# A nine-phase graph network kernel: edges laid out by partition, node sums as running sums on VectorE

## The chip, the cores and the metric

The kernel runs on one core of one Trainium2 chip. The metric is the device time of one execution in microseconds, the median of three runs. Five engines work beside each other: TensorE (PE, and PEld for its weight loads), VectorE (DVE), ScalarE (ACT), GpSimd (POOL) and SyncE (SP). POOL and SP also issue the DMAs of this kernel.

## What is computed

There are 12500 nodes with 64 features and 200000 edges sorted by target node. Four layers run one after the other, each followed by a residual and a layer norm. Every layer has the same kernel inside: read a row of the source node of each edge, and sum the rows that share a target. In short:

```python
def gcn(h, W, b):                       # layers 0 and 2; four and two of these
    msg = (h @ W)[src] * (dinv[src] * dinv[dst])[:, None]
    return segment_sum(msg, dst, n) + b

def gin(h, W1, b1, gamma, beta, W2, b2):   # layer 3, three times
    agg = segment_sum(h[src] * edge_weight1, dst, n)
    z = relu(batchnorm((h + agg) @ W1 + b1, gamma, beta))
    return relu(z @ W2 + b2)

def edge_net(x):                        # layer 1; t is edge_weight
    e = concat([x[src], x[dst]], axis=1)   # the two ends of the edge
    hid = silu(e @ W1 + silu(t[:, None] * Wt + bt) + b1)
    out = hid @ W2 + b2                    # 128 wide: half for each end
    return segment_sum(concat([out[:, :64], out[:, 64:]]), concat([src, dst]), n)
```

Layers 0, 2 and 3 make nine phases, k = 0 to 8. Layer 1 stands between phase 3 and phase 4.

## The kernel before

The edges are padded to 200704 and lie in 1568 tiles of 128, edge e in tile e // 128 and partition e % 128. So the 128 edges of a tile are neighbours in the sorted order, and few targets occur in one.

A phase does the following. `make_table` on DVE writes the node table, SP stores it to HBM (`store_table`, L384). Then comes the gather stage over 98 groups of 16 tiles, two groups to a turn of a loop, with two slots (h = 0, 1) of every buffer:

- POOL (`gather_edges`, L503 to L514) waits until `idx[:, h]` is filled and issues 16 indirect DMAs, L511, one for each tile: 128 rows of 256 bytes from the table into `rows[:, h]`.
- DVE (`pick_slots`, L1356) waits until PE is done with the group before last (`group_done`), copies the group's indices into `idx[:, h]` (L1365), and makes for each tile a 128x128 one-hot matrix `pick` that says which run of equal targets each edge belongs to (L1375, with the edge weight L1372).
- PE (`sum_runs`, L701) waits for all 16 gathers of the slot and for the picks. For each tile one fp32 matmul sums the runs (L715) and a second takes out the sum of the tile's last run as a column (L717).
- ACT (`take_sums`, L932) copies the sums to `stage` (L940) and the last runs to `tile_sum` (L941). SP stores `stage` to the HBM table `partial` (L459).

A run may go on from tile to tile. So after the gather stage `carry_runs` on DVE scans `tile_sum` (L1384), PE turns the result with 16 transposes (`turn_carries`, L737), ACT copies it (L947), and POOL adds it to `partial` with 16 indirect accumulating DMAs (`add_carries`, L524). `gather_nodes` then collects one row of `partial` for each node, 98 indirect DMAs in groups of seven (L537), and DVE, PE and ACT compute the nodes' new values from them (`finish_nodes`).

Layer 1 works on 196 groups of eight tiles. For each group POOL issues eight gathers of 512-byte rows (L548) and eight indirect accumulating DMAs by source node into eight tables `by_src` (L562). The target rows of a tile are one block of 128 rows of a compacted table, loaded by SP (eight DMAs for each group) and spread to the edges by a one-hot matmul (L832). DVE makes three more kinds of one-hot matrix, adds up the argument of the activation (L1604, L1606), finds repeats of a source within a tile (`same`, `earlier`), and computes `add_idx` (L1614). Four matmuls per tile follow: sums by target, merge of equal sources, last run, and a count of the edges of each source. The order of POOL is written by hand: gather of group m + 2, then the adds of group m.

Before phase 0 a loop over 98 groups counts the edges of each target node. DVE, ACT and POOL share the one-hot factors, POOL with five instructions per group (L500), and PE multiplies them. The loop has two slots as well.

In code and profile `Tally` is a step counter: `settle()` makes DVE wait for its own last result.

## Time and profile before

| | us |
|---|---|
| median of 3 runs | 26314.63 |
| lowest and highest run | 26314.56 and 26371.84 |
| the profiled execution, first to last instruction | 30463.0 |

| engine | busy us | share of the span |
|---|---|---|
| TensorE matmul | 16909.0 | 56% |
| TensorE weight load | 14520.6 | 48% |
| VectorE | 8025.7 | 26% |
| ScalarE | 2465.7 | 8% |
| GpSimd | 19166.7 | 63% |

The profiled execution took 4148 us longer than the median of the runs. Busy time of POOL is the time in which it makes the descriptors of its DMAs. PE's durations are modelled, so that only the start of a matmul, and what other engines do when it has ended, are taken as they stand. A line of a timeline gives start, duration, engine, line of the code, operation, tiles, count, and in brackets the idle time of that engine before it with what ended it.

### The profile page before, as it was taken

The page shows a single profiled execution, that of the slowest core. Times are in us where ns is not written, and L with a number is a line of the kernel's source. Part 1 is how long each engine was busy: PE and PEld are TensorE (multiplying, and loading weights), DVE is VectorE, ACT ScalarE, POOL GpSimd, SP SyncE. Part 2 cuts the span into 40 slices and gives each one's busy share as a digit, 9 for nine tenths or more (in the row PEclk, how much of TensorE's full clock was granted, in tenths as well). Part 3 has the DMA queues.
Part 4 walks back from the last instruction along what each step waited for, and adds up shares of the span by engine and source line. Part 5 has one row for each costly group of instructions (what it writes and reads, how often), then busy time and mean ns, then how long its engine had stood idle before and what let it go on. Part 6 is the DMA issues. An engine that isn't in the chain of part 4 may idle for free.

```text
span 30463.0 us, 269461 instructions
## 1 busy us (share of the span) xinstructions
PE 16909.0 (56%) x77726; PEld 14520.6 (48%) x77726; DVE 8025.7 (26%) x36043; ACT 2465.7 (8%) x5516; POOL 19166.7 (63%) x18983
## 2 busy tenths in 40 slices
PE   4666555456556544444444555555556655665655
PEld 4555455355445534444443455455445545554553
DVE  6443111111111125555554111111121111111112
ACT  4000000000000001111111000000000000000000
POOL 6665566666556658888885566566556656665664
PEclk9999999999999996666666555555555555555555
DMA  3111111111111115555554111111111111111111
GB/s 113 42 44 39 39 42 42 40 41 42 38 39 42 42 51 113 113 112 113 113 112 131 44 42 43 36 42 42 37 38 43 43 35 43 43 42 36 43 42 34
DMA packets 1337936, 1699.29 MB, mean 56 GB/s; under 512 B 427895, under 2 KB 848319, under 8 KB 1337598
## 3 DMA queue, kind: packets, MB, share of 16 engines
q0 software_dynamic: 782528, 714.40, 14.0%
q1 hardware_dynamic: 555360, 984.34, 9.2%
q8 instruction: 19, 0.31, 0.0%
q14 instruction: 29, 0.24, 0.0%
HBM read 922.51 MB, written 778.90 MB: 56 GB/s over the span
## 4 chain that ended last, share of the span: by engine, by line
POOL 19%; issue 16%; another core or an unknown queue 12%; PE 9%; DVE 4%; DMA 1%; ACT 0%; DVEq 0%; POOLq 0%; SPq 0%; ACTq 0%
POOL by_src L562 8%; POOL rows L511 8%; PE ps_main L715 5%; POOL rows L548 3%; PE ps_last L717 2%; DVE pick L1372 1%; DMA rows<-table,idx 1%; DVE pick L1375 1%; PE ps_main L758 1%; PE ps_out L784 0%; PE ps_main L752 0%; PE ps_out L773 0%; DMA by_src<-big,add_idx 0%; POOL partial L524 0%
## 5 line engine op out<-in xcount | busy, mean ns | idle before, releaser
L511 POOL DMA_INDIRECT rows<-table,idx x14112 | 13492.2, 956 | 8798.4 <-issue 4601.5
L715 PE MATMUL ps_main<-rows,pick 128*128 128x64 f32 x28224 | 9679.2, 441 | 6984.7 <-DMA rows<-table,idx 4535.8
L715 PEld LDWEIGHTS ps_main<-rows,pick 128*128 128x128 f32 x28224 | 7151.1, 312 | 7247.9 <-issue 7047.5
L717 PE MATMUL ps_last<-pick,rows 128*64 128x1 f32 x28224 | 5298.1, 254 | 1464.9 <-issue 1463.3
L717 PEld LDWEIGHTS ps_last<-pick,rows 128*64 128x64 f32 x28224 | 4136.8, 206 | 3069.2 <-issue 1465.9
L1365 DVE COPY idx<-src_idx 128x16 uint32 x882 | 161.4, 183 | 17462.8 <-remote 10447.3
L562 POOL DMA_INDIRECT by_src<-big,add_idx x1568 | 2510.9, 1601 | 492.4 <-issue 477.0
L940 ACT COPY stage<-ps_main 128x512 f32<-128x512 f32 x1764 | 947.5, 589 | 21312.0 <-remote 12916.8
L1375 DVE TENSOR_SCALAR pick<-iota_f,rank_g 128x128 f32<-128x128 f32 x9408 | 1901.8, 293 | 88.8 <-DVE rank_g L1367 3.4
L832 PE MATMUL ps_out<-big,own 128*128 128x128 f32 x3136 | 731.2, 427 | 2081.7 <-DVE own L1577 1055.5
L548 POOL DMA_INDIRECT rows<-table_s,idx x1568 | 1554.1, 991 | 492.1 <-issue 472.0
L832 PEld LDWEIGHTS ps_out<-big,own 128*128 128x128 f32 x3136 | 681.0, 329 | 2107.4 <-issue 2107.4
L537 POOL DMA_INDIRECT agg<-partial,nidx x882 | 859.2, 974 | 620.0 <-DVE nidx L1421 340.7
L1372 DVE TENSOR_SCALAR pick<-iota_f,rank_g,w_g 128x128 f32<-128x128 f32 x4704 | 1232.8, 368 | 44.5 <-DVE rank_g L1367 27.7
L845 PE MATMUL ps_main<-big,pick 128*128 128x128 f32 x3136 | 903.0, 367 | 203.8 <-issue 198.5
L846 PE MATMUL ps_main<-big,pick 128*128 128x128 f32 x3136 | 792.3, 334 | 119.7 <-issue 118.0
L845 PEld LDWEIGHTS ps_main<-big,pick 128*128 128x128 f32 x3136 | 610.6, 237 | 238.8 <-issue 237.7
L846 PEld LDWEIGHTS ps_main<-big,pick 128*128 128x128 f32 x3136 | 629.7, 244 | 186.7 <-issue 185.4
L847 PEld LDWEIGHTS ps_last<-pick,big 128*128 128x128 f32 x3136 | 630.9, 243 | 163.7 <-issue 161.9
L847 PE MATMUL ps_last<-pick,big 128*128 128x1 f32 x3136 | 549.8, 235 | 152.2 <-issue 149.0
L752 PE MATMUL ps_main<-ident,z 128*64 128x128 f32 x686 | 164.0, 417 | 637.6 <-DVE z L1415 395.1
L1593 DVE TENSOR_SCALAR pick<-big,src_c 128x128 f32<-128x128 int32 x1568 | 499.9, 319 | 67.1 <-issue 63.9
(256 smaller groups left out, 11172.0 us busy)
## 6 DMA issues: line engine op xcount, KB each, us to landing
partial<-stage SPq DMA_DIRECT2D x1078, 512.0 KB
rows<-table,idx POOLq DMA_INDIRECT x14112
big<-table_t SPq DMA_DIRECT2D x1568, 64.0 KB
big<-sorted_src_row SPq DMA_DIRECT2D x196, 512.0 KB
by_src<-hT SPq DMA_DIRECT2D x112, 448.0 KB, 4.9
own<-rank_line SPq DMA_DIRECT2D x196, 256.0 KB
big<-by_src SPq DMA_DIRECT2D x112, 448.0 KB
table<-own SPq DMA_DIRECT2D x126, 224.0 KB
```

Of the source, the lines that this page charges most:

```text
L511: pool.indirect_dma_start(out=rows[:, h, u * F:(u + 1) * F], out_offset=None, in_=table, in_offset=bass.IndirectOffsetOnAxis(ap=idx[:, h, ...
L548: pool.indirect_dma_start(out=rows_s[:, h, u * H:(u + 1) * H], out_offset=None, in_=table_s, in_offset=bass.IndirectOffsetOnAxis(ap=idx[:, ...
L562: pool.indirect_dma_start(out=by_src[u], out_offset=bass.IndirectOffsetOnAxis(ap=add_idx[:, h, u:u + 1], axis=0), in_=merged[:, h, u * H:( ...
L715: pe.matmul(ps_main[:, h * 2 + u // 8, (u % 8) * F:(u % 8 + 1) * F], pick[:, h, u], got, start=True, stop=True)
L717: ins = pe.matmul(ps_last[0:F, h, u:u + 1], got, pick[:, h, u, 0:1], start=True, stop=True)
L832: ins = pe.matmul(ps_out[:, u // 4, (u % 4) * H:(u % 4 + 1) * H], slot_hot[:, h, at], rows_t[:, h, at], start=True, stop=True)
L845: pe.matmul(ps_main[:, u // 4, at], pick1[:, h, u], got, start=True, stop=True)
L846: pe.matmul(ps_main[:, 2 + u // 4, at], same[:, h, u], got, start=True, stop=True)
L847: pe.matmul(ps_last[:, 0, u:u + 1], got, pick1[:, h, u, 0:1], start=True, stop=True)
L940: nc.scalar.copy(stage[:, h, b * 512:(b + 1) * 512], ps_main[:, h * 2 + b])
L1372: ins = ts(pick[:, h, u], iota_f[:], rank_g[:, h, u:u + 1], w_g[:, h, u:u + 1], ALU.is_equal, ALU.mult)
L1375: ins = ts(pick[:, h, u], iota_f[:], rank_g[:, h, u:u + 1], None, ALU.is_equal)
```

## The change

The edges now lie by partition: edge e is in partition e // 1568, at place e % 1568. A tile is one place of all 128 partitions, so its 128 edges are far apart in the sorted order, and neighbours of one partition follow each other in time.

- In the gather stage DVE keeps a running sum in each partition: `rows[u] = rows[u - 1] * mask[u] + rows[u]`, where the mask is 1 if the edge has the same target as the one before it. That is one `scalar_tensor_tensor` of 128x64 for each tile, each waiting for the last. The last edge of a run then holds its sum, and `rows` itself is stored. In phases 6 to 8 one multiplication of 128x896 by the edge weights comes before the chain of a group.
- `pick`, both matmuls of a tile, the copies on ACT, `stage` and `tile_sum` are gone from the stage.
- Groups have 14 tiles (`U`) and the buffers four slots (`S`): 112 groups and 28 turns in a phase. POOL waits before a group for its indices, for the store of the slot's last group and for the sums of the group three before.
- The carry of a phase is one matmul with a 128x128 matrix `chain`, one copy on ACT and one indirect DMA that adds one row to each partition.
- Layer 1 keeps its POOL order and its 196 groups of eight tiles. The target rows come from a table `fill_t` with one row for each edge, zero but at the first edge of a target, and a chain of eight steps fills them in; a second chain of eight makes the sums by target. `fill_t` has 103 MB; it is zeroed with 224 extra stores in phases 1 and 2. Each group's rows of it are one DMA in place of eight. The one-hot matrices for targets and source counts, the spreading matmul and three of the four matmuls of a tile are gone.
- The sources are counted in phase 0, with the count of the targets as the pattern: broadcast `tensor_tensor` comparisons on DVE, 128x1792 and 128x1372 elements, for each group. The count loop before phase 0 has 112 groups; its second factor is made for ten of 14 tiles by one subtraction on POOL and two activations on ACT, one after the other.
- The position of each node's sum follows from the degrees alone. The ranks, the count of run ends and the line of ranks in HBM are gone.

The core of the diff:

```diff
-U = 16
+U = 14
+S = 4
...
                 with pool.Fori(0, TURNS) as i:
-                    for h in range(2):
-                        pool.wait_ge(idx_ready, (i + TURNS * k) * 2 + h + 1)
+                    for s in range(S):
+                        n = (i + TURNS * k) * S + s
+                        pool.wait_ge(idx_ready, n + 1)
+                        pool.wait_ge(stored[s], (i + TURNS * k) * 16 + 16)
+                        pool.wait_ge(summed, n + 2)
                         pool.sem_inc(pool_go, 1)
                         for u in range(U):
...
-                for u in range(U):
-                    pool.indirect_dma_start(
-                        out=partial, out_offset=bass.IndirectOffsetOnAxis(ap=carry_idx[0:G, u:u + 1], axis=0),
-                        in_=carry_rows[0:G, u * F:(u + 1) * F], in_offset=None, compute_op=ALU.add,
-                    ).then_inc(carry_added, 16)
-                pool.wait_ge(carry_added, 16 * U * (k + 1))
+                pool.indirect_dma_start(
+                    out=partial, out_offset=bass.IndirectOffsetOnAxis(ap=carry_idx, axis=0),
+                    in_=carry_rows[:, 0:F], in_offset=None, compute_op=ALU.add,
+                ).then_inc(carry_added, 16)
+                pool.wait_ge(carry_added, 16 * (k + 1))
...
-                        for u in range(U):
-                            got = rows[:, h, u * F:(u + 1) * F]
-                            pe.matmul(ps_main[:, h * 2 + u // 8, (u % 8) * F:(u % 8 + 1) * F], pick[:, h, u], got,
-                                      start=True, stop=True)
-                            ins = pe.matmul(ps_last[0:F, h, u:u + 1], got, pick[:, h, u, 0:1],
-                                            start=True, stop=True)
...
+            def chain_carries(k):
+                pe.wait_ge(summed, G * (k + 1) + S)
+                pe.matmul(ps_last[:, 0, 0:F], chain, rows[:, S - 1, (U - 1) * F:U * F], start=True, stop=True).then_inc(carry_turned, 1)
...
+                    for s in range(S):
+                        n = (i + TURNS * k) * S + s
+                        v.wait_ge(rows_in[s], (i + TURNS * k) * (16 * U) + 16 * U)
+                        v.sem_inc(v_go, 1)
+                        if weighted:
+                            fresh = rows[:, s].rearrange("p (u f) -> p u f", f=F)
+                            weight = edge_w[:, bass.ds((i * S + s) * U, U)].unsqueeze(2).to_broadcast([P, U, F])
+                            step.up(tt(fresh, fresh, weight, ALU.mult))
+                        for u in range(U):
+                            before = rows[:, s, (u - 1) * F:u * F] if u else rows[:, (s - 1) % S, (U - 1) * F:U * F]
+                            settle()
+                            v.sem_inc(v_go, 1)
+                            step.up(nc.vector.scalar_tensor_tensor(
+                                rows[:, s, u * F:(u + 1) * F], before, mask_g[:, s, u:u + 1],
+                                rows[:, s, u * F:(u + 1) * F], ALU.mult, ALU.add))
                         settle()
+                        v.sem_inc(summed, 1)
+                        ahead = bass.ds((i * S + (s + S)) * U, U)
+                        nc.vector.tensor_copy(idx[:, s], src_idx_pad[:, ahead]).then_inc(idx_ready, 1)
+                        step.up(nc.vector.tensor_copy(mask_g[:, s], mask_pad[:, ahead]))
                         if k == 0:
+                            v.wait_ge(count_used, n + 1)
+                            v.sem_inc(v_go, 1)
+                            hot(hot_lo[:, s % 2], src_lo, bass.ds(n * U, U), U, P)
+                            hot(hot_hi[:, s % 2], src_hi, bass.ds(n * U, U), U, J).then_inc(count_ready, 1)
...
+                        if k in ZERO_PHASES:
+                            sp.dma_start(fill_v[:, bass.ds((i * S + s + ZERO_PHASES.index(k) * G) * ZW, ZW)],
+                                         zeros[:, 0:ZW]).then_inc(fill_zeroed, 16)
...
+                    nc.gpsimd.tensor_tensor(
+                        hot_hi[:, h, 0:HI_POOL], iota_h[:, 0:J].unsqueeze(1).to_broadcast([P, HI_POOL, J]),
+                        dst_hi[:, bass.ds((i * 2 + h) * U, HI_POOL)].unsqueeze(2).to_broadcast([P, HI_POOL, J]),
+                        ALU.subtract).then_inc(distance_ready, 1)
...
+                        def chain_tiles(target, fresh, last):
+
+                            for u in range(U1):
+                                before = target[:, h, (u - 1) * H:u * H] if u else last
+                                settled()
+                                step.up(nc.vector.scalar_tensor_tensor(
+                                    target[:, h, u * H:(u + 1) * H], before, mask1_g[:, h, u:u + 1],
+                                    fresh[:, h, u * H:(u + 1) * H], ALU.mult, ALU.add))
...
+                        step.up(tt(same[:, h], by_tile(src_b[:, h]), src_c[:, h].unsqueeze(2).to_broadcast([P, U1, P]), ALU.is_equal))
...
+                        step.up(tt(rows_s[:, h], rows_s[:, h], rows_t[:, h], ALU.add))
```

## Rows read from the trace of the kernel before

**Rows 1.** The page of the profiled execution: its span and section 1.
```profile
span 30463.0 us, 269461 instructions
...
PE 16909.0 (56%) x77726; PEld 14520.6 (48%) x77726; DVE 8025.7 (26%) x36043; ACT 2465.7 (8%) x5516; POOL 19166.7 (63%) x18983
```

**Rows 2.** Groups by line: busy us, mean ns, idle before and its releasers.
```profile
L511 POOL DMA_INDIRECT rows<-table,idx x14112 | 13492.2, 956 | 8798.4 <-issue 4601.5 <-DVE idx L1365 3758.8 <-DMA table<-own 438.0
L562 POOL DMA_INDIRECT by_src<-big,add_idx x1568 | 2510.9, 1601 | 492.4 <-issue 477.0 <-ACT tile_sum L1029 10.0 <-DMA by_src<-big,add_idx 2.8
L548 POOL DMA_INDIRECT rows<-table_s,idx x1568 | 1554.1, 991 | 492.1 <-issue 472.0 <-DVE idx L1563 12.1 <-DMA by_src<-big,add_idx 7.9
```

**Rows 3.** Windows, the nine gather stages: us, POOL busy, PEclk, DMA share, GB/s.
```profile
5763.70:8208.70 2445.00, 1498.98 (x1568) 1.00 0.16 42
...
24996.60:27404.10 2407.50, 1496.93 (x1568) 0.50 0.17 42
...
sum 21830.50, POOL 13492.09; mean POOL 1499.12
```

**Rows 4.** Timeline of phase 1 around one hand-over between PE and POOL.
```profile
5026.41 0.38 PE L717 MATMUL ps_last<-pick,rows 128*64 128x1 f32 x2
...
5033.17 0.94 POOL L511 DMA_INDIRECT rows<-table,idx  x1 [0.30 <-issue]
5034.38 1.07 ACT L940 COPY stage<-ps_main 128x512 f32<-128x512 f32 x2 [20.08 <-issue]
...
5035.41 1.03 POOL L511 DMA_INDIRECT rows<-table,idx  x1 [1.30 <-issue]
...
5035.91 0.66 PE L715 MATMUL ps_main<-rows,pick 128*128 128x64 f32 x2 [9.12 <-DMA rows<-table,idx]
```

**Rows 5.** Timelines of node gathers in phases 1 and 2, POOL beside DVE.
```profile
5628.52 0.95 POOL L537 DMA_INDIRECT agg<-partial,nidx  x1 [0.30 <-issue]
...
5709.31 0.62 DVE L1415 TENSOR_TENSOR z<-tmp,dinv 128x448 f32<-128x448 f32 x1 [0.24 <-DVE tmp L1412]
5709.57 1.18 POOL L537 DMA_INDIRECT agg<-partial,nidx  x1 [0.30 <-issue]
...
8412.52 1.09 DVE L1446 TENSOR_TENSOR hT<-hT,big 128x896 f32<-128x896 f32 x1 [7.80 <-ACT hT L971]
8413.03 1.41 POOL L537 DMA_INDIRECT agg<-partial,nidx  x1 [0.30 <-issue]
```

**Rows 6.** Windows of the nine ends of a gather stage (sum), timeline of phase 2's.
```profile
sum 574.60, POOL 221.55; mean POOL 24.62
...
8207.72 0.94 POOL L511 DMA_INDIRECT rows<-table,idx  x1 [0.30 <-issue]
8238.48 1.59 POOL L524 DMA_INDIRECT partial<-pick,carry_idx  x1 [29.81 <-ACT pick L947]
...
8267.11 1.54 POOL L524 DMA_INDIRECT partial<-pick,carry_idx  x1 [0.30 <-issue]
8271.28 1.02 POOL L537 DMA_INDIRECT agg<-partial,nidx  x1 [2.63 <-issue]
```

**Rows 7.** Layer 1's loop: its window (columns PE, PEld, DVE, ACT, POOL), timeline, one group.
```profile
11340.80:16388.10 5047.30, 2370.89 (x14129) 2230.07 (x14129) 2805.32 (x12746) 810.67 (x1377) 4065.03 (x3136) 0.64 0.54 112
...
13002.34 1.01 POOL L548 DMA_INDIRECT rows<-table_s,idx  x1 [0.30 <-issue]
...
13002.46 2.17 DVE L1579 SCALAR_TENSOR_TENSOR big<-w_eWt,time_c,w_ebt 128x128 f32<-128x128 f32 x8
...
L1614 DVE SCALAR_TENSOR_TENSOR add_idx<-earlier,src_idx 128x8 uint32<-128x8 f32 x196 | 33.4, 170 | 1523.6 <-POOLq L560 853.2 <-issue 670.3
```

**Rows 8.** The count loop's POOL line (duration ns min/median/max), and POOL's first gather.
```profile
L500 POOL TENSOR_SCALAR big<-iota_h,z x490: 530/677/682, 75.8 to 418.0; 128x98 bf16<-128x98 bf16 x164
...
441.03 1.16 POOL L511 DMA_INDIRECT rows<-table,idx  x1 [22.37 <-issue]
```

**Rows 9.** Timeline of short DVE operations in phase 7, each waiting for the last.
```profile
27650.63 0.15 DVE L1476 TENSOR_TENSOR bn<-bn 64x1 f32<-64x1 f32 x1
27650.82 0.15 DVE L1478 TENSOR_TENSOR bn<-w_gbe,bn 64x1 f32<-64x1 f32 x1
```

831 lines of the change are left out of this document (304 added, 527 removed).

## The prediction, made before the changed kernel was run

> **What bounds the kernel now.** I read the page first [rows 1]. POOL is busy 63% and PE 56%, so by shares alone nothing is full. The groups by line say more [rows 2]: L511, POOL's gather, has 14112 instructions and with its idle time takes 22291 us of the 30463. Of its idle time 4601.5 us is the gap of 0.30 us that stands behind every indirect DMA, and 3758.8 us is waiting for the indices from DVE at L1365. The windows of the nine gather stages [rows 3] add up to 21830.5 us, about 2426 for each stage, and the stage at half of PE's clock (0.50, that is 1.2 GHz) is no longer than the one at 1.00 (2.4 GHz). So PE's rate is not the cause of those waits. The hand-over shows what is [rows 4]: PE's last record of the group starts at 5026.41, and ACT, which waits for that work, starts only at 5034.38, some 7.6 us after the record's end. DVE gives the indices only then, and POOL comes back 5035.41.
>
> The execution was 4148 us longer than the median of the runs. If the 3758.8 us of waits are absent in a run that isn't profiled, 30463 − 3759 = 26704 us are left, 389 above the median. I take this reading: in the timed runs PE hands over in time and POOL issues without a break, and the 389 us, which I can't place, are the same before and after. Against a stage: 1568 gathers × (0.956 + 0.30) = 1970 us, plus some pauses of the queue, is about 2008 = 2426 − 3759/9. A stage of the timed runs is then bounded by POOL's issue, which the change doesn't shorten: 112 × 14 = 1568 gathers, as before. **So the removal of the picks, matmuls and copies is worth nothing in itself**; the sum is made of the rest.
>
> **The change, part by part** (against 26315).
>
> 1. *Ends of a phase.* The nine windows take 574.6 us, 63.8 each [rows 6]: 29.8 from the last gather's end to the first carry, 16 carries up to 8268.65 (30.2, or 1.91 each), 2.6 to the first node gather. After: landing of the last gather 1.8 (5033.17 + 0.94 to 5035.91, when PE goes on) [rows 4]; 14 dependent steps; the last store; one carry 1.54 + 0.30; landing 2.6. A step is a 128x64 `scalar_tensor_tensor`. The trace has 128x128 at 2.17 / 8 = 0.27 us [rows 7], small dependent ones at 0.19 from start to start [rows 9], and a wait of 0.24 for DVE's own result [rows 5]: I take 0.20 + 0.24 = 0.44 (bounds 0.19 and 0.51), 14 make 6.2 us. The store has 459 KB; at the 112 GB/s of the layer-1 window [rows 7] and the landing of 1.8 that is 5.9 us. The matrix `chain` and ACT's copy lie beside the store. Sum 18.4, so −45.4 × 9 = −408. The 29.8 us before held a late hand-over of up to 7.6 us, which the timed runs may not have; I give back half of it, +34. **−374** (−340 to −408).
> 2. *Layer 1's carry*: 15 of 16 accumulating DMAs at 1.91 [rows 6] go: **−29**. The preparation of layer 1 changes by less than I can price: 0 (−40 to +20).
> 3. *Interference that goes.* A gather takes 956 ns in the mean [rows 2], and one with nothing beside it 945 to 950 (0.95) [rows 5]. At most 9 ns × 14112 belong to picks beside it: **−127** (0 to −127).
> 4. *Interference that comes, the chain.* Beside eight 128x128 steps (13002.46 to 13004.63) a gather took 1.01 instead of 0.95 [rows 7], and the next lies in the same stretch; about 0.11 for eight, 0.014 each, 0.007 at half the size. × 14112 = **+99** (0 to +280; the upper end is 0.02 for each).
> 5. *The weights.* One 128x896 multiplication per group in three phases, 336 in all. The nearest row is a `tensor_tensor` of the same size: 1.09 us, and the gather that began 0.51 into it took 1.41, 0.46 more [rows 5]; the smaller one at 5709.31 (0.62 us) goes with 1.18. If starts are spread over POOL's 1.25 us cycle, some seven in eight operations catch one, with a mean of 0.4: 0.35 × 336 = **+118** (0 to +155).
> 6. *Counting the sources in phase 0.* Two comparisons per group, 1792 and 1372 elements wide. 128x448 takes 0.62 and 128x896 takes 1.09 [rows 5], so 0.15 + 1.05 ns for each element: 2.03 and 1.59, 3.6 us of DVE. A third of it held against POOL, as in 5: 1.25 × 112 = **+140** (0 to +300). DVE has the time: 3.6 + 6.2 of a group's 17.5 us.
> 7. *Layer 1.* POOL was busy 4065 of 5047.3 us [rows 7]; with its gaps of 0.30 behind 3136 DMAs that is 5006, so POOL bounds this loop too, 25.5 us a group, and DVE waited for it 7.8 us in each (1523.6 / 196 at L1614). Added: sixteen 128x128 steps (16 × 0.014 = 0.22), `same` and the sum of two SBUF tensors, 1024 elements each, against tensor_scalars that go: +0.5 × 196 = **+98** (−50 to +250). From add to add DVE needs about 20.7 us with steps at 0.51; cover is 4.8 us. PE, ACT and the one wide load instead of eight small ones lie beside POOL: 0.
> 8. *The count loop.* POOL's five instructions per group go at 677 ns each [rows 8], 3.5 us a group, 75.8 to 418.7; the first gather is at 441. After: 112 groups. DVE writes 1792 and 392 elements: 2.03 + 0.56 = 2.6 us. ACT's two activations of 980 elements, by 1.07 / 2 for 512 [rows 4], are 2 us in sequence with POOL. POOL's one subtraction of 980 elements has no row: between 0.7 (as one of 98 elements) and 6.6 (ten of those). I take 4.2 a group, between, for POOL starts again only when the slot is free: 112 × 4.2 = 470 + 76 + 5 against 441: **+109** (−60 to +380).
> 9. *Nothing:* boundaries of groups (four slots; a gather whose indices are there starts after 0.30 [rows 5]); POOL's two new waits, for a store eight to ten us long and the sums of a group three before (each has over 30 us; if that cover is gone, every gather of the group behind it waits); the 224 zero stores, at 0.16 of the DMA engines' time in a stage [rows 3]; indices and masks on DVE, under 1 us a group; the node stages.
>
> Of the port: beside a two-input `tensor_tensor` gathers took 1.41 and 1.18 [rows 5]. The Trainium skill, SBUF — State Buffer, § Who interferes with whom, says that such an instruction contends with GpSimd's reads, but infers that it doesn't stall descriptor making, which needs the write side; by the first half terms 5 and 6 stand, by the second they are 0 (rival A). The trace bears out the first half so far. For term 8 the Trainium skill, GPSIMD Engine Reference, § 3.1 Elementwise — side-by-side cycle accounting, has 4497 ns for an add of 2048 elements; my estimate from it is 2.15 us for 980, by which DVE would set the loop and term 8 be at its low end, −60.
>
> **Sum**: −374 − 29 − 127 + 99 + 118 + 140 + 98 + 109 = **+34**, so 26350 us.
>
> **Rivals.**
> - *A, POOL isn't disturbed.* The 1.41 and 1.18 were something else: the gather at 5035.41, after 1.30 of idle time, took 1.03 as well [rows 4]. Terms 4 to 6 fall away, and half of 7: −406. With the count loop 100 us cheaper as well: **25850**. For it: only two rows speak for the price. Against: both coincide to the tenth of a microsecond with a DVE operation.
> - *B, slower: layer 1's DVE chain becomes the bound.* Sixteen dependent steps stand between gather and add, and POOL's order is by hand, so every late `add_idx` stops all gathers behind it. It decides from a step of 0.51 + 4.8 / 16 = 0.81 us. At 1.0 us a group takes 25.5 + 16 × 0.19 = 28.5, +590 the steps of the gather stages still hidden: **26940**; at 0.9, 26630. For it: semaphore waits of 0.24 are known for one place only [rows 5], and each step waits for the one before. Against: DVE's 7.8 us of slack.
> - *C, the waits are partly real.* If a gather costs 1.18 us in a run that isn't profiled, the 14112 take 990 us less than I count, and the median before then holds as much waiting for PE, which the change removes: 26350 − 1000 to 1100 = **25300**. For it: the 389 us that I can't place. Against: at half of PE's clock a stage is not longer [rows 3], so PE has room enough.
> - *D, POOL isn't freed.* If a step costs over 1.2 us, 14 of them are longer than the 17.5 us of a group, and the stage is bound by DVE: at 1.4 us 19.6 + 1 a group, 3 us × 1008 more: **29400**, near 1.25 some 27000.
>
> **How the numbers follow.** About 0.3% (79 us) can be told from no change. The forecast's case has a chance of 0.55 and a range of its own of 26100 to 26600, from the bounds of terms 4 to 8: 0.28 within 0.3%, 0.11 faster, 0.16 slower. A has 0.17 and C 0.08, both faster; B 0.14 and D 0.06, both slower. Faster 0.36, same 0.28, slower 0.36. The range goes from 25800 to 26850: outside lie C, D and a third of B, with the tail of A some 0.2.
>
> **What the changed profile would show.** Gather stages near 2010 us each instead of 2426, with no wait of L511's successor for indices, so the profiled span falls by over 3000 us and comes near the median (if it doesn't, C or D). Mean of a gather: 963 ns by terms 3 and 4, 947 by A; in phases 6 to 8 one gather of 14 at 1.3. Phase ends of 18 us with one carry. DVE steps of 0.44 from start to start. Layer 1: 5150 us; its `add_idx` idle for over 4 us, else B. First gather at about 550.
>
> The prediction is wrong above all if timed gathers aren't 1.25 us, if a DVE step is twice what I take, or if POOL's subtraction is at an end of its bounds.

## The result, and the profile after

The changed kernel takes 26088.53 us in the median, the kernel before 26318.71 beside it: a ratio of 0.9908, with a 95% interval from 0.9894 to 0.9922, 230 us less. Run again beside some of the experiments, it took 26093.89 against 26364.23 (0.9898, 0.9882 to 0.9915), 270 us less. The forecast was 26350, 35 us slower than before. The range held the time; the sign was wrong.

The page of the changed kernel, its span, section 1 and the groups that answer to [rows 1, 2]:

```profile
span 26065.2 us, 138620 instructions
...
PE 2075.6 (8%) x10124; PEld 1661.3 (6%) x10124; DVE 8965.9 (34%) x27437; ACT 1241.7 (5%) x1659; POOL 19049.5 (73%) x18455
...
L470 POOL DMA_INDIRECT rows<-table,idx x14112 | 13564.0, 961 | 4736.9 <-issue 4736.9
L1151 DVE SCALAR_TENSOR_TENSOR rows<-rows,mask_g 128x64 f32<-128x64 f32 x14112 | 4025.8, 285 | 9292.3 <-DMA rows<-table,idx 7301.2
L519 POOL DMA_INDIRECT by_src<-big,add_idx x1568 | 2559.4, 1632 | 489.8 <-issue 469.6
L505 POOL DMA_INDIRECT rows<-table_s,idx x1568 | 1641.6, 1047 | 477.9 <-issue 471.2
L1146 DVE TENSOR_TENSOR rows<-rows,edge_w 128x896 f32<-128x896 f32 x336 | 367.1, 1092 | 3333.6 <-DMA rows<-table,idx 3333.6
```

The gather now waits for nobody: all its idle time is "issue". The profiled execution takes what the timed ones take, 4400 us less than that of before [rows 1].

The profiled execution of before [rows 1] can't be the other side of a comparison, for it holds 3759 us of waits that the timed runs don't have. One experiment below, `b_extra_waits`, is the kernel before with two waits that never hold. It takes the same time (ratio 1.000, 0.9991 to 1.001), and its profiled execution, with all matmuls in it, has no such waits: 26361.7 us. **It is the trace of the kernel before in what follows.** First its windows of the gather stages of phases 0, 2 and 6 and the sum of all nine, then the same of the changed kernel. Columns: window, us, busy PE, PEld, DVE, ACT, POOL, PEclk, DMA share, GB/s.

```profile
441.00:2433.30 1992.30, 1579.79 (x7760) 1355.66 (x7760) 976.49 (x5057) 109.61 (x291) 1491.97 (x1568) 1.00 0.20 51
4901.80:6892.30 1990.50, 1441.97 (x6208) 1232.34 (x6208) 357.56 (x1846) 109.61 (x291) 1490.48 (x1568) 1.00 0.20 51
19554.80:21546.60 1991.80, 1441.89 (x6208) 1232.26 (x6208) 452.92 (x1851) 109.61 (x291) 1492.61 (x1568) 0.50 0.20 51
sum 17923.20, PE 13115.06 PEld 11213.83 DVE 4125.72 ACT 986.51 POOL 13425.48; mean PE 1457.23 PEld 1245.98 DVE 458.41 ACT 109.61 POOL 1491.72
```

```profile
525.00:2645.20 2120.20, 144.53 (x1554) 123.73 (x1554) 866.50 (x1998) 0.00 (x0) 1642.63 (x1568) 1.00 0.17 48
5013.40:6983.00 1969.60, 0.00 (x0) 0.00 (x0) 475.29 (x1776) 0.00 (x0) 1492.08 (x1568) 1.00 0.25 78
19489.10:21449.70 1960.60, 0.00 (x0) 0.00 (x0) 596.87 (x1887) 0.00 (x0) 1483.08 (x1568) 0.50 0.19 52
sum 17861.80, PE 144.53 PEld 123.73 DVE 5033.01 ACT 0.00 POOL 13563.85; mean PE 16.06 PEld 13.75 DVE 559.22 ACT 0.00 POOL 1507.09
```

Phase 0 is 128 us longer. The eight other stages are 189 us shorter together, though POOL is about as busy in them (11921 us against 11934); in phase 2, 1490 of 1991 us became 1492 of 1970. What went is idle time of POOL, 177 of the 189 us, 22 a stage.

The nine ends of the stages (sum of the windows, before and after), and one end of the changed kernel as a timeline:

```profile
sum 571.60, PE 152.77 PEld 131.28 DVE 50.37 ACT 19.83 POOL 221.60; mean PE 16.97 PEld 14.59 DVE 5.60 ACT 2.20 POOL 24.62
```

```profile
sum 147.00, PE 7.34 PEld 5.68 DVE 47.73 ACT 1.91 POOL 14.85; mean PE 0.82 PEld 0.63 DVE 5.30 ACT 0.21 POOL 1.65
...
6982.09 0.94 POOL L470 DMA_INDIRECT rows<-table,idx  x1 [0.31 <-issue]
6994.33 1.63 POOL L481 DMA_INDIRECT partial<-carry_rows,carry_idx  x1 [11.30 <-DMA partial<-rows]
6998.39 0.97 POOL L494 DMA_INDIRECT agg<-partial,nidx  x1 [2.44 <-DMA partial<-carry_rows,carry_idx]
```

63.5 us an end became 16.3. In the timeline the first 11.3 us from the last gather's end to the carry are its landing (1.8), 14 steps of 0.43 and 3.5 for the last store. The difference of the two profiled executions is 296 us, and it falls apart like this (after less before, us): ends −425; eight gather stages −189; phase 0 +128; layer 1's loop +138 (5030.8 to 5168.4); count loop and what lies before the first gather +84 (441 to 525); layer 1's carry −30, its preparation −10, its finish +7; the node stages +1.

### The profile page after: what moved, and what is told of

Read it like the earlier page. It is cut to its first block, busy times and chain, and to the rows that moved or that the text cites. A ratio compares the mean times of both kernels' runs of the same rounds, so it can differ in the third digit from the quotient of the medians.

```text
span 26065.2 us, 138620 instructions
## 1 busy us (share of the span) xinstructions
PE 2075.6 (8%) x10124; PEld 1661.3 (6%) x10124; DVE 8965.9 (34%) x27437; ACT 1241.7 (5%) x1659; POOL 19049.5 (73%) x18455
## 4 chain that ended last, share of the span: by engine, by line
POOL 64%; issue 25%; DVE 4%; PE 3%; DMA 1%; ACT 1%; POOLq 1%; DVEq 0%; SPq 0%; ACTq 0%
POOL rows L470 51%; POOL by_src L519 8%; POOL rows L505 4%; POOL agg L494 1%; DVE big L1039 1%; PE ps_main L682 1%; PE ps_out L697 1%; DMA agg<-partial,nidx 0%; PE ps_main L676 0%; DMA by_src<-big,add_idx 0%; PE ps_out L708 0%; DVE big L1363 0%; DVE own L1363 0%; PE ps_main L774 0%; DVE big L1370 0%
## 5 line engine op out<-in xcount | busy, mean ns | idle before, releaser
L1151 DVE SCALAR_TENSOR_TENSOR rows<-rows,mask_g 128x64 f32<-128x64 f32 x14112 | 4025.8, 285 | 9292.3 <-DMA rows<-table,idx 7301.2
L1146 DVE TENSOR_TENSOR rows<-rows,edge_w 128x896 f32<-128x896 f32 x336 | 367.1, 1092 | 3333.6 <-DMA rows<-table,idx 3333.6
L750 PE MATMUL ps_main<-big,own 128*128 128x128 f32 x3136 | 727.9, 426 | 4417.6 <-ACT big L887 4417.6
L750 PEld LDWEIGHTS ps_main<-big,own 128*128 128x128 f32 x3136 | 679.4, 329 | 4466.1 <-issue 4466.1
L1039 DVE TENSOR_TENSOR big<-iota_h,big 128x1792 bf16<-128x1792 bf16 x448 | 846.9, 1949 | 13.8 <-PEq L636 0.5
L1363 DVE SCALAR_TENSOR_TENSOR own<-own,mask_g,big 128x128 f32<-128x128 f32 x1568 | 554.8, 354 | 234.1 <-issue 19.2
L1399 DVE SCALAR_TENSOR_TENSOR add_idx<-earlier,src_idx 128x8 uint32<-128x8 f32 x196 | 32.9, 168 | 1707.7 <-POOLq L517 1707.4
L1363 DVE SCALAR_TENSOR_TENSOR big<-big,mask_g 128x128 f32<-128x128 f32 x1372 | 486.3, 354 | 201.5
L630 PE MATMUL ps_out<-big 128*128 128x98 bf16 x3136 | 291.7, 280 | 2314.9 <-DVE big L1039 2314.9
L1370 DVE SCALAR_TENSOR_TENSOR big<-w_eWt,time_c,w_ebt 128x128 f32<-128x128 f32 x1568 | 431.4, 347 | 123.0 <-DVE own L1363 116.2
L1379 DVE CUSTOM_DVE_ANT_0 own<-own,low 128x128 f32<-128x128 f32 x1568 | 356.6, 291 | 36.5 <-DVE mask_g L1376 36.5
```

What stands on the lines that cost most here:

```text
L630: ins = pe.matmul(counts, hot_lo[:, h, u], hot_hi[:, h, u], start=False, stop=False, skip_group_check=True)
L750: ins = pe.matmul(ps_main[:, 2 * h + u // 4, (u % 4) * H:(u % 4 + 1) * H], same[:, h, u], hid[:, h, u * H:(u + 1) * H], start=True, stop=True)
L1039: return tt(target, iota_h[:, 0:width].unsqueeze(1).to_broadcast([P, n, width]), key[:, at].unsqueeze(2).to_broadcast([P, n, width]), ALU. ...
L1146: step.up(tt(fresh, fresh, weight, ALU.mult))
L1151: step.up(nc.vector.scalar_tensor_tensor(rows[:, s, u * F:(u + 1) * F], before, mask_g[:, s, u:u + 1], rows[:, s, u * F:(u + 1) * F], ALU. ...
L1363: step.up(nc.vector.scalar_tensor_tensor(target[:, h, u * H:(u + 1) * H], before, mask1_g[:, h, u:u + 1], fresh[:, h, u * H:(u + 1) * H], ...
```

## The experiments

Each time has been taken beside the kernel before. Differences "against the changed kernel" are against its 26094 us, where the kernel before had 26364; in the other calls it had 26348 to 26370.

### Is PE's work worth nothing?

`b_one_matmul`: the kernel before, half of the gather stages' matmuls gone.

```diff
                         for u in range(U):
...
-                            ins = pe.matmul(ps_last[0:F, h, u:u + 1], got, pick[:, h, u, 0:1],
-                                            start=True, stop=True)
+                        ins = pe.matmul(ps_last[0:F, h, 0:U], got, pick[:, h, U - 1, 0:U], start=True, stop=True)
```

> The kernel before, with the sixteen matmuls of a group at L717 replaced by one at its end (the sums of the last runs are left out, so the carries are not the real ones); half of PE's matmuls of the gather stages are gone. My first theory (PE has room in the timed runs, and its late hand-over is there only in the profiled one): the time stays within 40 us of the kernel before, and the profiled span, with half of PE's records, falls from 30463 us to under 29000. Rival C (the waits for PE are partly real in the timed runs): the time falls by over 300 us.

26313.99 us, 50 less than the kernel before (0.998, 0.9971 to 0.999), profiled at 26315.1. Two windows of it, an end and the stage behind it:

```profile
4695.70:4750.90 55.20, 9.34 (x50) 8.92 (x50) 5.44 (x5) 2.20 (x5) 24.60 (x17) 1.00 0.22 18
4888.80:6880.60 1991.80, 716.48 (x3298) 697.50 (x3298) 361.90 (x1847) 109.65 (x291) 1491.62 (x1568) 1.00 0.21 51
```

The stage is as long with 716 us of PE as with 1442. What it gains is in the ends, 55.3 instead of 63.5 (74 us for nine), where the last group's matmuls are waited for; some 20 us are lost again in the stages and in layer 1. So in the stages half of PE's work is free, as "nothing in itself" had it, and with clean profiled executions at the timed length rival C falls. Why the one profiled execution of [rows 1] had late hand-overs stays open: `b_extra_waits` had as many matmuls and none.

### The ends

`b_one_carry`: the kernel before with one carry DMA of 16.

```diff
-                for u in range(U):
+                for u in range(1):
                     pool.indirect_dma_start(
                         out=partial, out_offset=bass.IndirectOffsetOnAxis(ap=carry_idx[0:G, u:u + 1], axis=0),
```

> The kernel before with one of the 16 accumulating DMAs of each phase's carry (the other 15 are left out, so most carries are not added). My step 1 puts 15 x 1.91 us x 9 = 258 us of the ends of the phases into them: 0.990 of the kernel before. Rival: the carries wait for DMA rather than for POOL, and the one that is left costs more; 150 us or less.

26129.63 against 26370.10 (0.9909, 0.9892 to 0.9925): 240 us, of 258 expected. The landing that POOL waits for after it was 4.8 to 5.0 us there and 2.6 behind sixteen, which is the rest.

### POOL's pauses

In the trace of the kernel before every 112 gathers of a stage end in a pause. Its records 112 gathers apart:

```profile
5045.40 0.94 POOL L513 DMA_INDIRECT rows<-table,idx  x1 [2.17 <-issue]
...
5187.69 0.94 POOL L513 DMA_INDIRECT rows<-table,idx  x1 [2.04 <-issue]
```

There are 117 of them, 13 a stage, the first behind the 113th gather and then one every 112, 1.7 us each above the usual gap of 0.30; the changed kernel has none. Together they are 200 us. (The expectations below have 1.75 each, 205.) They stand at the same 13 places of every stage in the trace of [rows 1] too, with 1.9 to 2.8 us of idle time; the first two of phase 0:

```profile
614.25 0.95 POOL L511 DMA_INDIRECT rows<-table,idx  x1 [2.17 <-issue]
...
784.69 0.94 POOL L511 DMA_INDIRECT rows<-table,idx  x1 [2.17 <-issue]
```

Six runs ask why. Four change POOL's waits.

`b_extra_waits` (kernel before) and `a_two_waits` (changed kernel, the store's wait moved to DVE):

```diff
                         pool.wait_ge(idx_ready, (i + TURNS * k) * 2 + h + 1)
+                        pool.wait_ge(group_done, (i + TURNS * k) * 2 + h + 1)
+                        pool.wait_ge(idx_ready, (i + TURNS * k) * 2 + h + 1)
```

```diff
-                        pool.wait_ge(stored[s], (i + TURNS * k) * 16 + 16)
                         pool.wait_ge(summed, n + 2)
...
                         v.sem_inc(summed, 1)
+                        v.wait_ge(stored[s], (i + TURNS * k) * 16 + 32)
+                        v.sem_inc(v_go, 1)
```

> The kernel before with two more waits for POOL at the head of each group of gathers, on counts that have been reached already whenever the first wait is over (PE's group before last, and the indices once more), so that they never hold. In the records of the kernel before POOL pauses for 2.0 us after every 112 gathers of a stage, 13 times a stage; in the changed kernel, where POOL has three waits a group, there is no such pause. Theory W3: the waits make the difference; then the pauses go here too, 13 x 1.75 us in nine stages, about 200 us off the time of the kernel before. Rival G: it is something else (14 tiles a group, four slots, four completion semaphores); the pauses stay and the time is within 30 us of the kernel before.

> The changed kernel with POOL's wait for the slot's store given to DVE, which waits for it before it hands out the slot's next indices; POOL is left with two waits a group. Theory W3 (the number of waits keeps the pause of 2.0 us in 112 gathers away): some pauses may return, up to +200 us. Rival G: no pause returns, the time stays within 30 us of the changed kernel (26094), since DVE has 8 us of slack a group.

26370.96 against 26370.10, and 117 pauses; 26140.83 (0.9914), and no pause. The second is 47 us longer than the changed kernel, over the 30 that rival G allowed: 24 in phase 0 (2154 instead of 2130) and 16 in layer 1's loop; why isn't shown. The number of waits is not it.

`b_mid_wait` (kernel before, one wait more in mid-group, 8 gathers between two waits) and `a_pairs` (changed kernel, waits for two groups at once, 28 between two):

```diff
                         for u in range(U):
+                            if u == 8:
+                                pool.wait_ge(idx_ready, (i + TURNS * k) * 2 + h + 1)
+                                pool.sem_inc(pool_go, 1)
```

```diff
-                        pool.wait_ge(idx_ready, n + 1)
-                        pool.wait_ge(stored[s], (i + TURNS * k) * 16 + 16)
-                        pool.wait_ge(summed, n + 2)
+                        if s % 2 == 0:
+                            pool.wait_ge(idx_ready, n + 2)
+                            pool.wait_ge(stored[s], (i + TURNS * k) * 16 + 16)
+                            pool.wait_ge(stored[s + 1], (i + TURNS * k) * 16 + 16)
+                            pool.wait_ge(summed, n + 3)
```

> The kernel before with one more wait of POOL (on the indices, long reached) in the middle of a group, so that it never issues more than 8 gathers between two waits instead of 16. Theory R: the pause of 2.0 us in 112 gathers comes with runs of more than 14 gathers; it goes, 200 us off the kernel before. Rival S: it goes by completion semaphores or slots; the pauses stay, within 30 us of the kernel before.

> The changed kernel with POOL's waits for two groups taken together before every second group: 28 gathers between two waits instead of 14. Theory R: the pauses come back, 13 x 1.75 us in nine stages, +200 us against the changed kernel (26094). Rival S: no pauses, within 30 us of the changed kernel, for POOL's waits of the next group are over long before.

26367.36 (1.0001) with 117 pauses, 26121.80 (0.9911) with none. How many gathers go between two waits isn't it.

`b_four_sems`: the kernel before, with two completion semaphores for each slot.

```diff
-                            ).then_inc(rows_in[k // 3][h], 16)
+                            ).then_inc((rows_in if u < 8 else rows_hi)[k // 3][h], 16)
...
-                        pe.wait_ge(rows_in[k // 3][h], (i + TURNS * (k % 3)) * (16 * U) + 16 * U)
+                        pe.wait_ge(rows_in[k // 3][h], (i + TURNS * (k % 3)) * (8 * U) + 8 * U)
+                        pe.wait_ge(rows_hi[k // 3][h], (i + TURNS * (k % 3)) * (8 * U) + 8 * U)
```

> The kernel before with the gathers of a slot counted by two completion semaphores (eight tiles each) instead of one, four in a turn as in the changed kernel. Theory S: the pause hangs on how many completions one semaphore takes; the pauses go or come half as often, 100 to 200 us off the kernel before. Theory R: no difference, within 30 us.

`a_two_sems`: the changed kernel, four slots on two semaphores.

```diff
-        rows_in = [sem("rows_in%d" % s) for s in range(S)]
+        rows_in = [[sem("rows_in%d_%d" % (q, s)) for s in range(2)] for q in range(2)]
...
-                        pool.wait_ge(summed, n + 2)
+                        pool.wait_ge(summed, n + 3)
...
-                            ).then_inc(rows_in[s], 16)
+                            ).then_inc(rows_in[k // 5][s % 2], 16)
```

> The changed kernel with four slots still, but slots 0 and 2 counted by one completion semaphore and 1 and 3 by another, as with the two slots of the kernel before; POOL waits for the sums of the group two before instead of three, which are done 8 us earlier than it needs them. Theory S (the pause of 2.0 us after every 112 gathers comes with two completion semaphores taken in turn): 13 pauses a stage are back, 9 x 13 x 1.75 = +205 us against the changed kernel (26094), so 26290 to 26310. Rival: it was the slots or the group's size as well; no pauses, within 40 us.

`b_four_sems` took 26178.29 against 26366.68 (0.993, 0.9913 to 0.9946), 188 us less, and has no pause in a gather stage. `a_two_sems` took 26342.92 against 26347.66 (0.9999), 249 us above the changed kernel where 205 were expected, and has 117 pauses again. One stage of each and, of the second, two pauses that lie 112 gathers apart:

```profile
4855.50:6824.40 1968.90, 1441.88 (x6208) 1232.25 (x6208) 362.36 (x1847) 109.64 (x291) 1491.30 (x1568) 1.00 0.20 52
```

```profile
5080.80:7071.70 1990.90, 0.00 (x0) 0.00 (x0) 476.29 (x1776) 0.00 (x0) 1491.10 (x1568) 1.00 0.27 77
...
5224.07 0.94 POOL L470 DMA_INDIRECT rows<-table,idx  x1 [1.99 <-issue]
...
5366.07 0.94 POOL L470 DMA_INDIRECT rows<-table,idx  x1 [2.07 <-issue]
```

The kernel before, matmuls and all, has the short stage of 1969 us with four semaphores, and the changed kernel the long one of 1991 with two. **The pauses hang on the completion semaphores** that the gathers of a stage count on: two or four. Whether it is their number or the share of the gathers that each takes, the two runs don't separate, for both change together; no other number was tried. Layer 1's loop, whose 3136 DMAs count on three (two for the gathers, one for the adds), has no such pause in either kernel. What POOL does in a pause, and why 112, no run shows. (The pauses are 203 us of the 249. Layer 1's loop is 27 us longer and the nine ends 22, where the last store and the carry land 1.1 to 1.3 us later; neither is explained.)

### What the picks cost a gather, and what the chain costs

`b_one_pick` makes one pick a group in the kernel before, `a_one_step` one step of the chain in the changed one.

```diff
-                        for u in range(U):
+                        for u in range(1):
                             if weighted:
                                 ins = ts(pick[:, h, u], iota_f[:], rank_g[:, h, u:u + 1], w_g[:, h, u:u + 1],
```

```diff
-                        for u in range(U):
+                        for u in range(1):
                             before = rows[:, s, (u - 1) * F:u * F] if u else rows[:, (s - 1) % S, (U - 1) * F:U * F]
```

> The kernel before with one pick per group instead of 16 (all tiles use the first; 15 one-hot matrices of a group are left out), so DVE does next to nothing beside the gathers. My step 3 says that the picks cost a gather 9 ns, 127 us in all: 0.995 of the kernel before. Rival, from the clean records (a gather beside nothing takes 0.941, the mean is 0.950): 9 ns belong to them too, 120 us, but then the chain of the changed kernel (mean 0.948) takes nearly as much and nothing is gained by the exchange. Second rival: the picks cost nothing; within 30 us.

> The changed kernel with one step of the chain per group instead of 14 (13 of 14 edges of a partition are not added up). My term 4: 0.007 us of a gather for each step beside it, 99 us, and 13 x 0.42 us less at the ends of the nine phases, 50 us: 150 us less than the changed kernel. By the clean records (mean gather 0.948, without anything beside it 0.941 to 0.945): 30 to 90 us for the gathers, 80 to 140 us in all. Rival: the steps are too short to hold POOL; 50 us, the ends alone.

26296.49 against 26366.68 (0.9973): the picks cost 70 us, 8 a stage, where step 3 had up to 127. 26009.98, 84 less than the changed kernel. One stage of `a_one_step`, as short as any run had:

```profile
5024.30:6981.30 1957.00, 0.00 (x0) 0.00 (x0) 62.80 (x333) 0.00 (x0) 1479.40 (x1568) 1.00 0.27 78
```

1957.0 against 1966.2 to 1968.9 in phases 2 to 8 of the changed kernel run again: the chain costs a stage 9 to 12 us, about 90 in all, and an end some 5.5. (Layer 1 was 43 us longer in this run and phase 0 22, which hides part of it.) So the exchange of picks for the chain costs 20 us.

### DVE against POOL: the wide instructions

`a_hot_split`: phase 0's comparisons in 28 pieces. `a_hot_gaps`: in 14, with a wait after each. `a_hot_ts`: as 28 `tensor_scalar`.

```diff
-                            hot(hot_lo[:, s % 2], src_lo, bass.ds(n * U, U), U, P)
-                            hot(hot_hi[:, s % 2], src_hi, bass.ds(n * U, U), U, J).then_inc(count_ready, 1)
+                            for u in range(U):
+                                hot(hot_lo[:, s % 2, u:u + 1], src_lo, bass.ds(n * U + u, 1), 1, P)
+                                ins = hot(hot_hi[:, s % 2, u:u + 1], src_hi, bass.ds(n * U + u, 1), 1, J)
+                            ins.then_inc(count_ready, 1)
```

```diff
+                            for u in range(0, U, 2):
+                                step.up(hot(hot_lo[:, s % 2, u:u + 2], src_lo, bass.ds(n * U + u, 2), 2, P))
+                                settle()
+                                v.sem_inc(v_go, 1)
+                                step.up(hot(hot_hi[:, s % 2, u:u + 2], src_hi, bass.ds(n * U + u, 2), 2, J))
+                                settle()
+                                v.sem_inc(v_go, 1)
```

```diff
+                            for u in range(U):
+                                ts(hot_lo[:, s % 2, u], iota_h, kg[:, s % 2, u:u + 1], None, ALU.is_equal)
+                                ins = ts(hot_hi[:, s % 2, u], iota_h[:, 0:J], kg[:, s % 2, U + u:U + u + 1], None, ALU.is_equal)
```

> The changed kernel with the two wide comparisons of phase 0 (1792 and 1372 elements) cut into 28 of one tile each (128 and 98 elements); same work, same order. Theory L: a DVE instruction with two SBUF inputs keeps POOL's descriptor making out until it ends, so what counts is the length of one instruction; a gather that starts under it is late by what is left of it, less 0.12 us. Then the gathers of phase 0 fall from a mean of 1.047 us to at most 0.97, its gather stage from 2120 us to about 1990, and the time by 120 to 150 us against the changed kernel (26088 to about 25950). Rival W: POOL is slowed by how much DVE does; 28 instructions take more DVE time (5 us a group in place of 3.5), so 0 or up to 60 us slower. Rival C: phase 0 is slow because counting on PE or the semaphores add waits; 0.

> The changed kernel with the two comparisons of phase 0 cut into seven pieces of two tiles each, and after every piece DVE waits for its own result (about 0.2 us). In the kernel cut into 28 pieces without waits one gather of a group took over 4 us and came free only when the last piece was done. Theory T: POOL is kept out until an unbroken train of two-input DVE instructions ends; a gap of 0.2 us lets it in, so the five to six gathers beside the pieces are each late by 0.1 us or so and none by more than 0.4: phase 0's mean from 1.047 to about 0.99, the time 60 to 100 us less than the changed kernel. Rival W: the DVE time beside POOL counts (3.5 us in pieces as before, more with their starts): 0 to +60. Rival S: any DVE pieces shut POOL out until the whole set is done, gaps or not: over 7 us a group, +500 us.

> The changed kernel with phase 0's comparisons as 28 tensor_scalar instructions of one tile each (the key is a per-partition scalar, so one operand only comes as a tensor), after two small copies of the keys; the form in which the kernel before makes its one-hot factors. Theory I: only a second tensor operand from SBUF shuts POOL out; the mean gather of phase 0 goes to 0.95 to 0.96 and the time falls by 120 to 150 us against the changed kernel. Rival S: every unbroken train on DVE does it, whatever its operands: as with the 28 pieces, +180 us or more.

`a_hot_split`: 26306.55, some 200 us slower, where 120 to 150 faster was expected. Timeline of the changed kernel (two instructions, x2) and of this one (x28) at the same place:

```profile
1005.89 3.52 DVE L1039 TENSOR_TENSOR big<-iota_h,big 128x1792 bf16<-128x1792 bf16 x2
1006.71 2.02 POOL L470 DMA_INDIRECT rows<-table,idx  x1 [0.30 <-issue]
...
1009.04 1.19 POOL L470 DMA_INDIRECT rows<-table,idx  x1 [0.30 <-issue]
```

```profile
1005.10 5.31 DVE L1039 TENSOR_TENSOR big<-iota_h,big 128x128 bf16<-128x128 bf16 x28 [0.15 <-issue]
...
1005.80 0.96 POOL L470 DMA_INDIRECT rows<-table,idx  x1 [0.30 <-issue]
1007.06 4.17 POOL L470 DMA_INDIRECT rows<-table,idx  x1 [0.30 <-issue]
```

The gather at 1006.71 is 1.07 us late and ends 0.82 after the first of the two instructions. The one at 1007.06 is 3.22 us late and ends 0.82 after DVE's last piece: it was kept out by pieces without a gap as if they were one instruction.

That is not the whole rule. The gather at 1005.80 starts into the same train of 28 and is hardly late, and so it is in all 111 groups where gathers meet the train: one that starts 0.4 to 0.9 us into it is at most 0.1 us late, and the last one that meets it is kept out to its end. And between the two wide instructions, which have no gap either, a gather does get in. Which gather a train lets through, no run explains.

`a_hot_gaps` took 25960.71 (−133, more than the 60 to 100 expected) and `a_hot_ts` 25950.84 (−143); phase 0's stage is 1976 and 1982 us in them instead of 2130. So what kept gathers back here are instructions with two tensor operands in SBUF that follow each other without a gap, long or short; a gap of 0.2 us, or the second operand as a scalar, lets them in (the longest gather of phase 0 took 1.11 us in both). The Trainium skill, SBUF — State Buffer, § Who interferes with whom, has such an instruction contend with GpSimd's reads, and infers that it leaves descriptor making alone; the first half agrees with these runs and the inference, for these indirect DMAs, doesn't (3.22 us late). They read their indices from SBUF (`idx`), so what is kept out may be that read, early in the DMA, and not the making of descriptors; no run separates the two.

`a_shift`: a memset ahead of the weights' multiplication, to move it.

```diff
+                            nc.vector.memset(tmp[:], 0.0)
                             step.up(tt(fresh, fresh, weight, ALU.mult))
```

> The changed kernel with one memset of 448 elements on DVE just ahead of the 896-element multiplication of phases 6 to 8; it writes a tile that nothing reads there, and only delays the multiplication by its length, 0.3 to 0.5 us. In the changed kernel the multiplication always starts about 0.19 us after a gather and ends 0.03 after the start of the next, because DVE is released by POOL's own landings. Theory L: moved by 0.5 us it covers the next gather's start, which is then late by about 0.4 us: 336 x 0.4 = +130 us (at a shift of 0.3: +70), all in gathers at one place in the group of phases 6 to 8. Rival N: this multiplication doesn't touch POOL at all (its second input is broadcast); 0.

26214.92, 121 us slower, where 130 was expected by theory L; its three weighted stages are 91 us longer than in the changed kernel run again (5994.5 against 5903.3). The changed kernel first, then `a_shift`:

```profile
22506.30 0.94 POOL L470 DMA_INDIRECT rows<-table,idx  x1 [0.30 <-issue]
22506.49 1.09 DVE L1146 TENSOR_TENSOR rows<-rows,edge_w 128x896 f32<-128x896 f32 x1 [9.90 <-DMA rows<-table,idx]
22507.55 0.95 POOL L470 DMA_INDIRECT rows<-table,idx  x1 [0.30 <-issue]
```

```profile
22504.25 1.03 DVE L1147 TENSOR_TENSOR rows<-rows,edge_w 128x896 f32<-128x896 f32 x1
22504.91 1.18 POOL L470 DMA_INDIRECT rows<-table,idx  x1 [0.30 <-issue]
```

Here the multiplication starts 0.19 after a gather has started and ends as the next one starts. It is released by the landing of POOL's own gathers, so it meets nearly the same point of POOL's cycle each time: in 333 of 336 groups it starts 0.01 to 0.25 us after a gather (median 0.11; in the second profile 0.10 to 0.35, median 0.20), and no gather beside it took over 1.02. The memset moves it by some 0.4 to the middle of the cycle. There it holds the next gather up by 0.19 in the mean, and the steps behind it cost the four gathers after that 0.04 to 0.05 each, where they cost 0.09 together in the changed kernel: 0.27 us a group, × 336 = 92.

`a_l1_split` cuts layer 1's three wide instructions into eight each (edits as in `a_hot_split`).

```diff
-                        step.up(tt(rows_s[:, h], rows_s[:, h], rows_t[:, h], ALU.add))
+                        for u in range(U1):
+                            cut = slice(u * H, (u + 1) * H)
+                            step.up(tt(rows_s[:, h, cut], rows_s[:, h, cut], rows_t[:, h, cut], ALU.add))
```

> The changed kernel with the three DVE instructions of 1024 elements in layer 1 (the comparison for the repeats, the sum of source and target rows, the sum with the time term) each cut into eight of 128. Theory L: in a group of eight, the seventh gather (1.608 us in the mean against 0.94) and the fourth and first accumulating DMA (1.993 and 1.706 against 1.55) go back to about 1.0 and 1.6; 1.2 us x 196 groups, so the loop falls from 5168 us by 180 to 240 and the time to about 25880. Rival W (work, not length): DVE has about 2 us more work per group, 0 or slower. Rival B: DVE's own chain bounds the loop; then 2 us more per group, +400 us.

26144.67, 51 slower, where 180 to 240 less was expected. The last gather of a group (the eighth; the expectation counts it as the seventh) fell from 1.61 to 0.97, but the second accumulating DMA rose from 1.59 to 2.43, and two others by 0.10 and 0.16. Against the changed kernel run again the gathers of a group lost 0.55 us and its accumulating DMAs gained 0.83: eight pieces without a gap cost no less than one wide instruction, and other DMAs meet them.

`a_hot5`: POOL's share of the count loop halved.

```diff
-HI_POOL = 10
+HI_POOL = 5
```

> The changed kernel with the second factor of the count loop before phase 0 made on POOL for 5 of 14 tiles instead of 10 (9 instead of 4 on DVE). Theory L: DVE and POOL keep each other out, so their instructions add up: 2.03 + 1.0 on DVE and 1.0 on POOL is 4.0 us a group, as now (4.01): 0 to -30 us in all, and the DVE instruction of 882 elements takes as long as POOL's and its own together. Rival P: the chain POOL, two activations with a table load, PE through two slots sets the 4.01 us; POOL and ACT have half the elements, so the loop goes to DVE's 3.1 us a group and the time falls by about 100 us.

26057.01, 37 less; the loop 414.1 instead of 449.6 us, nearer to theory L (0 to −30) than to P (−100). DVE's second instruction of a group, by shape, in the changed kernel and in this one:

```profile
L1039 DVE TENSOR_TENSOR big<-iota_h,big 128x392 bf16<-128x392 bf16 x111 | 242.0, 2180 | 0.0
...
L454 POOL TENSOR_TENSOR big<-iota_h,big 128x980 bf16<-128x980 bf16 x112 | 214.0, 1911 | 273.4 <-PE ps_out L630 235.6 <-PEq L636 37.8
```

```profile
L1039 DVE TENSOR_TENSOR big<-iota_h,big 128x882 bf16<-128x882 bf16 x110 | 205.9, 1872 | 0.0
```

392 elements took 2.18 us and 882 took 1.87. By the 0.15 + 1.05 ns an element of the forecast they need 0.56 and 1.08; the rest is waiting for POOL's instruction (1.91 and 1.10 us). It goes the other way as well: in the first groups of the changed kernel DVE's 1792 elements took 3.68 us instead of 2.03 beside a subtraction begun 0.02 earlier, and POOL's second subtraction, begun under it, took 3.60 instead of 1.9. Each engine keeps the other out.

### The changed kernel itself, and a version that beats both

> The changed kernel itself, beside the others of this call, as their base. All theories: 0.990 to 0.992 of the kernel before.

26093.89 against 26364.23, as told above.

`a_best` is the changed kernel with `a_hot_ts`, the comparison for the repeats as eight `tensor_scalar`, and `HI_POOL = 0`, with POOL's, ACT's and PE's parts of that factor taken out.

```diff
-                        step.up(tt(same[:, h], by_tile(src_b[:, h]), src_c[:, h].unsqueeze(2).to_broadcast([P, U1, P]), ALU.is_equal))
+                        for u in range(U1):
+                            ins = ts(same[:, h, u], by_tile(src_b[:, h])[:, u], src_c[:, h, u:u + 1], None, ALU.is_equal)
+                        step.up(ins)
```

> The changed kernel with three edits: phase 0's comparisons as 28 tensor_scalar instructions (143 us in the run of that alone), the comparison for repeats in layer 1 as eight tensor_scalar instructions (theory I, a second tensor operand from SBUF shuts POOL out: the seventh gather of a group goes from 1.61 to about 1.0 us, 196 x 0.6 = 120 us), and the count loop's second factor wholly on DVE (theory L, DVE and POOL exclude each other there, 4.01 us a group = both added, less their starts: 3.55 us a group, 50 us). Sum 310 us less than the changed kernel, about 25780. Rival W for layer 1 (POOL is slowed by DVE's amount of work): 190 us less.

25765.49 against 26370.10 (0.9771, 0.9755 to 0.9787), 328 us less than the changed kernel, of 310 expected: phase 0's stage 1973 us (−157), layer 1's loop 5063 (−91), the first gather at 457 (−67). The last gather of a group in layer 1 is back at 0.95.

## Why the prediction was wrong

Step by step, predicted and measured (us):

| step | predicted | measured | where |
|---|---|---|---|
| PE's, ACT's and the picks' removal in the stages | 0 | 0 for half of PE's work | `b_one_matmul` |
| 1 ends | −374 | −425 | windows |
| 2 layer 1's carry, preparation | −29, 0 | −30, −10 | trace |
| 3 picks beside gathers | −127 | −70 | `b_one_pick` |
| 4 chain beside gathers | +99 | about +90 | `a_one_step` |
| 5 weights | +118 | 0 | stages 6 to 8, `a_shift` |
| 6 sources in phase 0 | +140 | +143 | `a_hot_ts` |
| 7 layer 1's loop | +98 | +138 | trace |
| 8 count loop | +109 | +84 | trace |
| 9 nothing: POOL's pauses | 0 | −200 | `b_four_sems`, `a_two_sems` |
| sum | +34 | −280 | traces: −296 |

The two traces are each the fastest execution of their runs; the medians differ by 230 and 270 us.

**Step 9 failed**, with about three fifths of the error (200 of 330 us by the traces), and it turns the sign by itself. The forecast named "some pauses of the queue" in the sum of a stage and carried them over as a property of the issue; it listed four slots under "nothing". It asked what four slots do for waits, and not what else there is one of for each slot: the completion semaphore. That semaphores are behind it nothing in the trace of before shows. But the pauses themselves stand in it, 2.2 us at the same 13 places of each stage and without a cause, and a resource whose count the change doubles should have stood as a rival with these 200 us. What the runs showed in place of step 9's nothing: 188 us less from four semaphores in the kernel before, and the 117 pauses back with two in the changed one.

**Step 5 failed in its assumption**, not in its rows. That a two-input instruction of 896 elements holds up the gather that begins under it is what `a_shift` shows too. But its start was taken as spread evenly over POOL's cycle, and it is locked to it: within 0.25 us after a gather's start in 333 of 336 groups, where it hurts nothing (118 us forecast, 0 measured). Rival A is wrong with it: the interference is there, in phase 0 and layer 1, at the size forecast.

**Step 6 came out in part by luck**: it took a third of DVE's 3.6 us as an average, and what happens is that two gathers of each group are late, by 1.07 and 0.24, in nearly every group the same: 1.31 × 112 = 147. **Step 8** came near for another reason than the forecast's. It had POOL and ACT in sequence at 4.2 us a group, between two bounds; measured are 4.01, in which DVE hardly idles but waits inside its second instruction for POOL's. The estimate of 2.15 us for POOL's subtraction was good (1.91), but what the forecast drew from it, a loop at DVE's pace and −60, failed by that exclusion.

**Step 3 was mis-sized**: of the mean of 956 ns [rows 2] only 951 are in the clean trace; the rest belonged to gathers behind the waits of that one execution (5035.41, 1.03 us) [rows 4]. **Step 1** came out by −17 for a shorter end (16.3 instead of 18.4 us; the last store took 3.5, not 5.9), and by −34 for the late hand-over that was given back: the clean trace has an end of 63.5 us with no lateness in it, so that the matmuls of the last group really take so long. **Step 7** was short by 40: the last gather of a group takes 1.61 us instead of 0.97 (by `same`, as `a_best` shows) and the fourth accumulating DMA 1.99 instead of 1.67. Steps 2 and 4 held. One sum of the forecast is wrong by itself: by its terms 3 and 4 the mean of a gather is 956 − 9 + 7 = 954 ns, not 963; measured is 961, with phase 0's comparisons in it.

The main reading held: the waits for PE in the profiled execution aren't there in the timed ones, POOL's issue bounds the stages, and freeing PE of half its work gave the stages nothing. Rivals B, C and D did not come about: layer 1's DVE waits 8.7 us a group for POOL (1707.7 / 196 at L1399), and a step takes 0.50 there and 0.43 in the stages.

## What to carry to other kernels

Where one engine issues everything back to back, look for what interrupts it on a period of its own, and ask which count the change alters, semaphores too: here a few lines that double the completion semaphores give 188 us to the kernel before, where the whole rewrite brings 230 to 270. Keep two-input DVE instructions that run beside POOL's DMAs apart by gaps, or give one operand as a scalar; cutting them up was no help where the pieces followed each other without a gap. An instruction that is released by the very engine that it may disturb meets it at one fixed point, so work the overlap out from that offset and not from an average.

## What the runs showed of the hardware

POOL pauses for 2.0 us after every 112 indirect DMAs of a gather stage that counts on two semaphores, and doesn't where it counts on four (117 and 0 pauses, both ways round). A train of 28 short two-input instructions on DVE kept a gather out for 3.22 us, while the gather before it, begun early in the same train, came through within 0.1 us. And one profiled execution of a program can be 4148 us longer than its other runs, nearly all of it by late hand-overs from PE in the gather stages (3907 of the 4101 us that it has over the clean trace), while another of nearly the same program has none.
